# Linear attention layer: cosine product moved from VectorE to GpSimd, residual written into the output bank by ScalarE

**Trace summary.** How to read it: one execution, slowest core, us unless ns; L and a number is a source line. 1 busy time by engine, 2 the same in 40 slices (tenths; PEclk the granted TensorE clock), 3 DMA queues, 4 the chain that set the end, 5 groups by cost and what they waited for, 6 DMA issues and landing times.

```text
span 572.1 us, 12875 instructions
## 1 busy us (share of the span) xinstructions
PE 560.8 (98%) x4135; PEld 529.9 (93%) x4135; DVE 467.1 (82%) x1475; ACT 371.0 (65%) x1037; POOL 220.7 (39%) x324
## 2 busy tenths in 40 slices
PE   8999999999999999999999999999999999999996
PEld 8899999999999999999999999999998888888885
DVE  5888789778877997797789778877887899878876
ACT  5987556656765755676556656766976777754543
POOL 3782224233223432332234233223356789613221
PEclk9999999999999999999999999999999999999999
DMA  8806000000000000000000000000000000001012
GB/s 331 296 1 230 2 1 3 1 1 0 0 0 0 0 0 0 0 0 0 0 0 0 0 0 0 0 0 1 2 1 1 1 2 1 1 1 38 2 36 77
DMA packets 9152, 14.71 MB, mean 26 GB/s; under 512 B 1568, under 2 KB 6688, under 8 KB 9120
## 3 DMA queue, kind: packets, MB, share of 16 engines
q1 hardware_dynamic: 8848, 14.04, 6.9%
q10 hardware_dynamic: 272, 0.26, 0.1%
HBM read 12.20 MB, written 2.10 MB: 25 GB/s over the span
## 4 chain that ended last, share of the span: by engine, by line
PE 85%; DVE 6%; POOL 3%; ACT 3%; issue 1%; DMA 0%; DVEq 0%; POOLq 0%
PE bank L655 68%; PE bank L758 5%; PE bank L740 3%; PE bank L761 2%; PE bank L665 2%; PE bank L742 1%; PE bank L871 1%; PE bank L934 1%; ACT prob L1161 1%; PE bank L947 1%; POOL qkv L473 1%; DVE raw L1808 1%; POOL prob L513 0%; ACT big L1134 0%; DVE xn L1775 0%
## 5 line engine op out<-in xcount | busy, mean ns | idle before, releaser
L526 POOL TENSOR_SCALAR prob<-prob,rowinv 128x256 f32<-128x256 f32 (+1 forms) x127 | 96.2, 770 | 267.2 <-DVE rowinv L1589 267.2
L655 PE MATMUL bank<-xT,big 128*128 128x256 f32 x984 | 129.5, 283 | 0.1
L655 PEld LDWEIGHTS bank<-xT,big 128*128 128x128 f32 x984 | 123.2, 191 | 1.0 <-issue 0.2
L1161 ACT ACTIVATE prob<-prob,negmax 128x128 f32<-128x128 f32 (+1 forms) x256 | 112.8, 445 | 8.4 <-DVE negmax L1573 8.4
L655 PE MATMUL bank<-wp,oT 128*128 128x256 f32 x768 | 102.5, 283 | 0.4 <-DVE oT L1519 0.3
L655 PEld LDWEIGHTS bank<-wp,oT 128*128 128x128 f32 x768 | 96.8, 190 | 1.4 <-DVE oT L1519 0.8
L1123 ACT ACTIVATE qT<-bank 128x512 fp32r<-128x512 f32 x68 | 40.6, 597 | 72.2 <-PE bank L655 71.4
L655 PE MATMUL bank<-pT,v 128*128 128x512 f32 (+1 forms) x384 | 79.8, 343 | 0.6 <-DVE pT L1519 0.5
L655 PEld LDWEIGHTS bank<-pT,v 128*128 128x128 f32 x384 | 63.2, 189 | 9.9 <-issue 1.0
L1519 DVE TENSOR_TENSOR pT<-bank,pT 128x512 fp32r<-128x512 f32 (+1 forms) x128 | 65.1, 551 | 3.0 <-ACT pT L1123 2.9
L1123 ACT ACTIVATE pT<-bank 128x512 fp32r<-128x512 f32 (+1 forms) x128 | 55.2, 483 | 12.1 <-PE bank L758 10.0
(11 more groups left out here) (188 smaller groups left out, 1004.6 us busy)
## 6 DMA issues: line engine op xcount, KB each, us to landing
raw<-in_wq SPq DMA_DIRECT2D x4, 512.0 KB, 6.5
raw<-in_wp SPq DMA_DIRECT2D x4, 512.0 KB, 6.9
x<-in_x SPq DMA_DIRECT2D x7, 256.0 KB, 7.1
out<-x SPq DMA_DIRECT2D x6, 256.0 KB, 2.2
raw<-in_w_gu SPq DMA_DIRECT2D x2, 640.0 KB, 5.0
raw<-in_w_in SPq DMA_DIRECT2D x1, 768.0 KB, 4.5
raw<-in_w_down SPq DMA_DIRECT2D x1, 640.0 KB, 6.6
raw<-in_wk SPq DMA_DIRECT2D x1, 512.0 KB, 3.9
```

The lines of the kernel that those rows point to most:

```text
L526: m = pool.tensor_scalar(prob[:, j % 2, 0, a:b], prob[:, j % 2, 0, a:b], rowinv[:, j % 2, r:r + 1], None, ALU.mult)
L655: m = pe.matmul(out, lhs(a), rhs(b), start=first and i == 0, stop=last and i == len(passes) - 1, skip_group_check=True)
L1161: m = act.activation(prob[:, j % 2, i, a:b], prob[:, j % 2, i, a:b], ACT.Exp, scale=-1.0, bias=negmax[:, 2 * i + r:2 * i + r + 1], accum_o ...
```

**Old kernel.**

- median of 3 runs: 573.84 us (573.68 to 574.78)
- profiled execution: 573.93 us, its span 572.1 us
- TensorE matmul busy: 560.8 us (98%)
- TensorE weight load busy: 529.9 us (93%)
- VectorE busy: 467.1 us (82%)
- ScalarE busy: 371.0 us (65%)
- GpSimd busy: 220.7 us (39%)
- granted TensorE clock (mean): 0.998

**Computes.**

```python
def _L1_attn_ref(X, W_in, b_in, W_out, b_out):
    ...
    def feature_map(x):
        norm = jnp.sqrt(jnp.sum(x * x, axis=-1, keepdims=True))
        return x / jnp.maximum(norm, 1e-12)
    D = X.shape[-1]
    QKV = jnp.einsum('bsd,ed->bse', X, W_in) + b_in
    Q, K, V = jnp.split(QKV, 3, axis=-1)
    rot_dim = D // 2
    Q = rope(Q, rot_dim)
    K = rope(K, rot_dim)
    A = jnp.sum(feature_map(K) * V, axis=-2)
    Y = A[:, None, :] * Q
    Y = jnp.einsum('bsd,ed->bse', Y, W_out) + b_out
    return Y + X
...
x = x + _L1_attn_ref(_layernorm(x, axis=-1), L1_attn_W_in, L1_attn_b_in, L1_attn_W_out, L1_attn_b_out)
```

**Modification.** GpSimd takes the product of k with the cosines over from VectorE, between the inverse norm and the sum of the products. ScalarE no longer writes the residual into x but into the bank bY, and the output matmuls accumulate onto it (`start=False`). GpSimd's row addition of b_out falls away; VectorE's last addition takes bY and the row b_out and writes x. ScalarE's residual moves from after `linear_q` of an earlier round to before `weigh` of the round that precedes the output matmuls, for the last two batches to the end of ScalarE's work on the layer, and waits until bY is free.

```diff
@@ -245,8 +245,7 @@
         s_fp = sem("ternary_out_in_psum")
         s_fa = sem("ternary_added")
         s_ln = sem("linear_xn_ready")
-        s_lres = sem("linear_residual_ready")
-        s_lres1 = sem("linear_residual_half")
+        s_lres = sem("linear_residual_in_psum")
         s_lT = sem("linear_xT_in_psum")
         s_lhi = sem("linear_xT_hi")
         s_llo = sem("linear_xT_lo")
@@ -473,6 +472,12 @@
                     m = pool.tensor_tensor(k_sin[q][:, :, e, :], k[:, :, 1 - e, :], sin[:, :, e, :], ALU.mult)
                 m.then_inc(s_lks, 1)
 
+            def k_cosine(n):
+                q = n % 2
+                k = k_sb[q][:, :, 0:P].rearrange("p t (e i) -> p t e i", e=2)
+                cos = rope[:, 0, :, 0, :].rearrange("p t (i e) -> p t e i", e=2)
+                pool.tensor_tensor(k_cos[q], k, cos, ALU.mult).then_inc(s_lkc, 1)
+
             def k_rotate(n):
 
                 q = n % 2
@@ -512,10 +517,6 @@
                     pool.wait_ge(s_lG, 2 * n - 2)
                 pool.tensor_tensor(xw[n % 2][:, :, D:D + 1], k_bound[:, :].rearrange("p (t o) -> p t o", o=1),
                                    exponent[:, 0:ST].rearrange("p (t o) -> p t o", o=1), ALU.pow).then_inc(s_lki, 1)
-
-            def linear_bias(n):
-                wait_apart(pool, s_lres1, n + 1)
-                add_row(n, 1).then_inc(s_lres, 1)
 
             def normalise(n, j):
 
@@ -597,13 +598,12 @@
                     q_rotate(n - 1)
                 k_sine(n)
                 k_inverse(n)
+                k_cosine(n)
                 k_rotate(n)
                 if n == 1:
                     inv_std_twice(NB - 1)
                 if n == NB - 2:
                     inv_std(NB)
-                if n > 0:
-                    linear_bias(n - 1)
                 if n == 2:
                     ternary_bias(NB - 1)
                 if n == 3:
@@ -619,7 +619,6 @@
             for n in range(NB):
                 linear(n)
             q_rotate(NB - 1)
-            linear_bias(NB - 1)
 
 
             def finish(b, q):
@@ -936,16 +935,15 @@
                     m.then_inc(s_lG, 1)
 
             def linear_out(n):
+
                 pe.wait_ge(s_ly, 2 * n + 2)
                 if n == 0:
                     pe.wait_ge(s_rawl[1], 48)
-                    pe.wait_ge(s_ya, NB)
-                else:
-                    pe.wait_ge(s_la, n)
+                pe.wait_ge(s_lres, n + 1)
                 for t in range(ST):
                     for k in range(KT):
                         m = pe.matmul(bY[:, t * D:(t + 1) * D], yT[:, k, t * P:(t + 1) * P], lin_out[:, k, :],
-                                      start=t + k == 0, stop=t + k == 2, skip_group_check=True)
+                                      start=False, stop=t + k == 2, skip_group_check=True)
                 m.then_inc(s_lo, 1)
 
             def linear(n):
@@ -1233,7 +1231,6 @@
                             exps(n, J - 1)
                             o_hi(n, j)
                             linear_x_hi(1, 1)
-                            linear_residual(0)
                         if j == J - 1:
                             k_squares(0)
                     if j == J - 1:
@@ -1309,12 +1306,13 @@
 
             def linear_residual(n):
 
-                act.wait_ge(s_ln, n + 1)
+                act.wait_ge(s_lrs, n + 2)
+                act.wait_ge(*((s_la, n) if n > 0 else (s_ya, NB)))
                 for t in range(ST):
-                    xs = x[:, bass.ds(ST * n + t, 1), :].rearrange("p o d -> p (o d)")
-                    m = act.activation(xs, xs, ACT.Identity, bias=l_scale[:, 1, ST * n + t:ST * n + t + 1],
-                                       scale=l_scale[:, 0, ST * n + t:ST * n + t + 1])
-                m.then_inc(s_lres1, 1)
+                    at = ST * n + t
+                    m = act.activation(bY[:, t * D:(t + 1) * D], x[:, at:at + 1, :].rearrange("p o d -> p (o d)"), ACT.Identity,
+                                       bias=l_scale[:, 1, at:at + 1], scale=l_scale[:, 0, at:at + 1])
+                m.then_inc(s_lres, 1)
 
             def order_wv():
 
@@ -1383,6 +1381,8 @@
                 linear_x_hi(n + 1, (n + 1) % 2) if n + 1 < NB else gated_x_hi(0)
                 if n > 1:
                     k_squares(n)
+                if n < NB - 1:
+                    linear_residual(n - 1)
                 weigh(n)
                 linear_y(n - 1)
                 linear_q(n)
@@ -1390,8 +1390,7 @@
                     ternary_hi(NB - 1)
                 if n == NB - 1:
                     gated_x_hi(1)
-                if n < NB - 1:
-                    linear_residual(n + 1)
+                    linear_residual(n - 1)
                 if n == 1:
                     for i in (DOWN0, DOWN1):
                         late_layer_hi(i)
@@ -1475,11 +1474,11 @@
 
             weigh(0)
             k_squares(1)
-            linear_residual(1)
             for n in range(1, NB):
                 linear(n)
             gated_silu(0, 0)
             linear_y(NB - 1)
+            linear_residual(NB - 1)
             hidden_hi(0, 0)
 
 
@@ -1676,7 +1675,6 @@
                             linear_moments(NB - 2)
                     if j == J - 1 and last:
                         k_copy(0)
-                        k_cosine(0)
                     if j == J - 1:
                         o_lo(n, j)
                     if (j < J - 3 or not last) and not first:
@@ -1763,6 +1761,12 @@
                 xs = x[:, bass.ds(ST * n, ST), :].rearrange("p t d -> p (t d)")
                 dve.tensor_tensor(xs, out_bank[:, :], xs, ALU.add).then_inc(done, 1)
 
+            def linear_add(n):
+
+                dve.wait_ge(s_lo, n + 1)
+                dve.tensor_tensor(x[:, ST * n:ST * (n + 1), :], bY[:, :].rearrange("p (t d) -> p t d", t=ST),
+                                  biases[:, 1:2, :].to_broadcast([P, ST, D]), ALU.add).then_inc(s_la, 1)
+
             def linear_apply(n):
                 dve.wait_ge(s_lrs, n + 2)
                 if n == 0:
@@ -1788,13 +1792,6 @@
                 dve.tensor_tensor(k_sb[n % 2], bK[n % 2][:, :].rearrange("p (t d) -> p t d", t=ST),
                                   b_k.rearrange("p (o d) -> p o d", o=1).to_broadcast([P, ST, D]), ALU.add).then_inc(s_lke, 1)
 
-            def k_cosine(n):
-                q = n % 2
-                dve.wait_ge(s_lke, n + 1)
-                k = k_sb[q][:, :, 0:P].rearrange("p t (e i) -> p t e i", e=2)
-                cos = rope[:, 0, :, 0, :].rearrange("p t (i e) -> p t e i", e=2)
-                dve.tensor_tensor(k_cos[q], k, cos, ALU.mult).then_inc(s_lkc, 1)
-
             def q_products(n):
                 dve.wait_ge(s_lqe, n + 1)
                 if n == 0:
@@ -1829,22 +1826,20 @@
                     if n == 3:
                         ternary_lo(NB - 1)
                     k_copy(n)
-                    k_cosine(n)
                     if n == NB - 2:
                         ln_moments(NB, 0)
                     if n < NB - 1:
-                        add_bank(n - 2, bY, s_lo, s_lres, s_la)
+                        linear_add(n - 2)
                         linear_x_lo(n + 1, (n + 1) % 2)
                         linear_sum(n - 1)
                     else:
                         gated_x_lo(0)
                         gated_apply(1)
                         linear_sum(n - 1)
-                        add_bank(n - 2, bY, s_lo, s_lres, s_la)
+                        linear_add(n - 2)
                 else:
                     linear_sum(n - 1)
                     linear_x_lo(n + 1, (n + 1) % 2)
-                    k_cosine(n)
                     ternary_moments(NB - 1)
                 if n == 2:
                     down_weights_lo(0, 3 * D, DOWN0)
@@ -2033,14 +2028,14 @@
             gated_x_lo(1)
             linear_sum(NB - 1)
             q_products(NB - 1)
-            add_bank(NB - 2, bY, s_lo, s_lres, s_la)
+            linear_add(NB - 2)
             dve.wait_ge(s_gn, 2)
             ln_moments(NB + 1, 2)
             hidden_tile(0, 0)
             hidden_tile(0, 1)
             gated_apply(2)
             hidden_lo(0, 0)
-            add_bank(NB - 1, bY, s_lo, s_lres, s_la)
+            linear_add(NB - 1)
 
 
             gated(0, True, False)
```

**Predicted.** The prediction took TensorE as nearly the bound of the linear layer; -2.0 us recovered, +0.5 us at the start and +0.5 us before the last two output products gave -1.0 us, so 572.8 us, range 571.7 to 574.1.

**Outcome.** About level: a run takes 0.18% less time than it did.

The changed kernel took 573.09 us (median of 20 runs, 572.19 to 573.80) against 573.93 us for the kernel before, measured beside it (20 runs). The measured ratio is 0.9982, 95% interval 0.9976 to 0.9988: 1.03 us faster, with an interval of about 0.7 to 1.4 us. (The two medians lie 0.84 us apart, inside that interval.) The profiled span went from 572.1 to 571.5 us; the granted clock was 1.00 in every stretch of the layer.

What follows compares the result with a forecast made beforehand.

Steps and rivals of the forecast that it cites:

- TensorE nearly bounds the stage, so the middle holds nothing to win: In the linear layer's stretch TensorE is busy 63.37 of 66.00 us; closing every gap would gain 2.63 us.
- VectorE's 3.4 us of cosines are relief: The change takes eight cosine products of 425 ns, 3.4 us together, from VectorE; GpSimd gets a product of about 0.8 us.
- Normalising gets some tenths back per batch beside the row additions: VectorE's normalising, 865 ns on xn and longest beside row additions, was expected to shorten by some tenths per batch.
- About 2.0 us are recoverable: Of TensorE's 2.63 us of idle time in the linear layer's stretch, about 2.0 us lie on the path and can be won.
- The residual costs 0.5 us at the start: ScalarE's residual moves ahead of the first batch's weighing; about 0.5 us of new idle time on TensorE was expected.
- The residual fits into ScalarE's wait in the middle: In the middle rounds the residual, two activations of 588 ns, fits into ScalarE's wait for the inverse.
- The residual costs 0.5 us before the last two products: For the last two batches the residual moves to ScalarE's queue's end; 0.5 us together of new TensorE idle time was expected.

**Why the prediction was right in its sum, and what carried it.**

The forecast was 1.0 us faster, as 2.0 us won, less 0.5 us of new idle time at the start of the linear layer and 0.5 us before its last two output products (the matmuls with W_out, one group for each of the eight batches). The kernel came out 1.03 us faster (ratio 0.9982, 0.9976 to 0.9988). On TensorE the changed kernel loses 0.43 us up to the first output product, wins 2.25 us from there to the sixth and gives 0.61 us back up to the eighth. The three terms were near in size, but that the sum was met to 0.03 us is luck: the gain was told as a by-product, a wait that was counted as won grew, and the last 0.5 us came from another cause.

**The main cause of the gain is that the row additions of b_out left GpSimd. In the kernel before they cost time not by occupying GpSimd but by what they did to VectorE, which ran beside them.** With the additions simply left out, the kernel before became 2.2 us faster (0.9961). With each replaced by two powers of 128x2 values, which occupied GpSimd no less (11.6 us, where the eight additions took about 11), it became 2.8 us faster (0.9952), and VectorE's normalising of 128x256 fell from 865 and 700 ns (in its two buffers) to 440 and 438 ns. In the changed kernel it takes 645 and 521 ns. The clearest single case in the kernel before is VectorE's operation on 128x2 values and the row addition on GpSimd beside it:

```profile
487.61 1.01 DVE L1880 TENSOR_SCALAR ternary_variance<-ternary_moments 128x2 f32<-128x2 f32 x1
```

```profile
487.31 1.28 POOL L460 TENSOR_TENSOR x<-x,biases 128x512 f32<-128x512 f32 x1
```

The first starts 0.30 us into the second and ends at 488.62 us, just after the addition, which ends at 488.59 us. In the kernel with the powers the same operation, begun 0.07 us into a power, took 0.17 us:

```profile
485.36 0.17 DVE L1883 TENSOR_SCALAR ternary_variance<-ternary_moments 128x2 f32<-128x2 f32 x1
```

```profile
485.29 1.34 POOL L520 TENSOR_TENSOR spare<-ones,exponent 128x2 f32<-128x2 f32 x2
```

The page "SBUF — State Buffer" of the Trainium skill, under "Who interferes with whom", says that VectorE in its two-port modes and GpSimd compete for one pair of SBUF ports, and that the loser is blocked until the other's instruction ends. The trace agrees for the row addition, with 1.01 instead of 0.17 us, though no run here shows in which mode VectorE's operation ran; for the power, beside which the same operation took 0.17 us, the measurement differs from it.

Point by point:

- *TensorE nearly bounds the stage, so the middle holds nothing to win.* Right. From the third to the fifth output product the rounds take 6.87 and 6.84 us before, 6.79 and 6.78 us after, and 6.88 and 6.82 us with the row additions left out. But TensorE's 2.63 us of gaps were not the most that could be won: with the powers in place of the additions the eighth product started 2.83 us earlier than before, as TensorE's busy time up to there fell too, from 56.78 to 55.75 us.
- *VectorE's 3.4 us of cosines are relief.* This step failed as a term of its own. With the cosines alone moved to GpSimd, and the row additions kept, the kernel was 1.2 us slower (1.0021). Up to the third output product it was 1.49 us ahead: there most of VectorE's normalising was over when the row additions started, and its two tiles took 1.26 instead of 2.65 us; then two rounds took 7.47 us each instead of 6.87 and 6.84, with GpSimd busy without a recorded wait, and the last sum over the tokens came 1.33 us later behind the sixth product than before. So once the cosines are on GpSimd, the time of the row additions there counts as well. With the cosines back on VectorE and the rest of the change in place it was 1.15 us faster (0.9980), as fast as with the whole change within the interval.
- *Normalising gets some tenths back per batch beside the row additions.* Right, and undersold: it was told as a by-product and was the main gain. In the changed kernel a tile of normalising took 0.22 and 0.18 us less than before (645 and 521 ns).
- *About 2.0 us are recoverable.* Right in size: 2.2 us with the row additions left out, and 2.25 us in the changed kernel between its first and sixth product. But the forecast counted TensorE's wait of 0.9 us for the weighed normalised x (xn), ahead of the last sum over the tokens, into this, and that wait grew to 1.2 us.
- *The residual costs 0.5 us at the start.* Right in size by the trace: the first output product came 0.43 us later. With the first residual moved into an earlier wait of ScalarE the trace was 0.53 us shorter up to the last product; the time, 1.2 us under before (0.9979, 0.9970 to 0.9988), can't confirm that it stays in the whole.
- *The residual fits into ScalarE's wait in the middle.* Right for the changed kernel, where TensorE has no wait in the middle for yT (q as scaled by ScalarE for the output product) and ScalarE's idle time ahead of weighing fell from 8.5 to 2.6 us. In the tightest round it fits because the cosines are off VectorE: with them back, the residual waited 0.99 us for its bank bY there instead of 0.28 us, and TensorE 0.49 us for yT behind it. This is what the move of the cosines buys; the whole change and the change without it are not told apart by the times.
- *The residual costs 0.5 us before the last two products.* The size was met, 0.61 us; the cause was another one. The seventh product starts 0.17 us later behind the last sum than before, and the eighth 0.10 us later behind the seventh. The larger part, 0.34 us, is the longer wait of the last sum, and it comes from GpSimd's order: the cosine product and the sum of k's products stand ahead of the rstd (the inverse deviation of the layer norm) of the next layer's first batch, for which VectorE waits 1.22 us and with it the last batch's copy of k and weighing. With that rstd computed ahead of the cosines the kernel was 1.9 us under before (0.9967), and 0.67 us under the whole change by the trace. The prediction never asked what else stands in GpSimd's queue behind the new product.

**What to carry to other kernels.**

A GpSimd operation on wide operands is to be priced by what VectorE does beside it, not only by its own time: look for VectorE operations whose mean is well over their shortest case, and see which GpSimd operation they overlap. Work moved to an engine with idle time delays what stands behind it in that engine's queue, so read the next few entries of the queue and who waits for them, above all in the first and the last round. Where a loop is bound by one engine, the gain of a change lies in the rounds that differ from the others, and timing the bound engine's groups from a common zero shows which these are.

**What the runs showed of the hardware that was not expected.**

It is not the length of a GpSimd instruction that holds VectorE up. Here are two tiles of normalising beside two powers on GpSimd, in the kernel with powers in place of row additions (GpSimd's and VectorE's timelines):

```profile
463.43 1.39 POOL L520 TENSOR_TENSOR spare<-ones,exponent 128x2 f32<-128x2 f32 x2
463.85 0.74 DVE L1778 TENSOR_SCALAR xn_b<-x,linear_negated_mean,linear_rstd 128x256 f32<-128x256 f32 x2 [0.31 <-ACT prob L1367]
```

The same two tiles in the kernel before, beside one row addition:

```profile
465.26 1.28 POOL L460 TENSOR_TENSOR x<-x,biases 128x512 f32<-128x512 f32 x1
465.68 1.34 DVE L1775 TENSOR_SCALAR xn_b<-x,linear_negated_mean,linear_rstd 128x256 f32<-128x256 f32 x2 [0.32 <-ACT prob L1364]
```

Both start 0.42 us into GpSimd's work. The normalising takes 0.74 us inside the powers' 1.39 us (the shortest two tiles of this size in the layer before take 0.72 us), and it takes 1.34 us beside the addition of 1.28 us. A GpSimd instruction that held VectorE up from start to end, whatever it moves, would have done so in both; the measurement shows it for the wide operands alone. One round earlier the difference is larger, 0.73 us beside two powers and 2.65 us beside two additions, but there the first power itself took 1.54 us instead of the usual 0.70, so that round is the less clean one.
